# A new last step, and an opening with the maxima of odd launches in other banks, weights turned after the last launch and the constant row filled by GpSimd

### What does this kernel compute?

```python
res = layernorm(x_tok, norm_w, norm_b)
q = einsum('bsc,hcd->bshd', res, Q_W) + Q_b      # k and v in the same way
qk = einsum('bshd,bthd->bhst', q, k) / sqrt(256)
o = einsum('bhst,bthd->bshd', softmax(qk), v)
o = einsum('bshd,hdc->bsc', o, O_W) + O_b + x_tok
m = layernorm(o, ln2_w, ln2_b)
out = gelu(m @ W1.T + b1) @ W2.T + b2 + o
```

### Which lines change?

It touches the two ends of the kernel only; steps 0 to 15 run the same tasks in the same order.

The last step is written out. The residual goes into x1 (image 15 is loaded there again, early) in place of y, the second layernorm's means and variances are summed by TensorE from both channel blocks, without GpSimd's pair sums, O3 comes after the first mean, the gelu is done by halves, and its table is loaded by an earlier gelu of one column.

In the opening image 0 is loaded by halves, VectorE makes the pair sums of its means, GpSimd fills the constant row of k_stack, ScalarE makes the upper parts of the weights, and v's lower part is made between the launches. Odd launches go to the banks of scores_t and pv, and TensorE waits for the maxima of launch i - 2, where it waited for those of launch i - 1. The MLP weights are turned after launch 21 and copied by ScalarE, and the biases that need them are summed after the shift's transpose.

```diff
...
+TAIL = ["SUM3", "O0", "O1", "O2", "MEAN2_0", "O3", "MEAN2_1", "VAR2_0", "VAR2_1"] + [
+    f"{w}_{i}" for w in ("W1", "W2") for i in range(4)]
...
 }
-TURN_WEIGHTS, OTHER_BIASES = 10, 12
+SQUARES_AT, HALVES_AT, V_PARTS_AT = 7, 9, 1
...
     STACK_DMAS = 6 * COL_TILES
...
     def tasks(b):
+        if b == B:
+            return TAIL
...
-        scores_t = psum("scores_t", [P, BANKS_T, HALF])
+        scores_pv = psum("scores_pv", [P, BANKS_T + 1, HALF])
+        scores_t, pv = scores_pv[:, 0:BANKS_T, :], scores_pv[:, BANKS_T, :]
         scores_q = psum("scores_q", [P, BANKS_Q, HALF])
-        pv = psum("pv", [P, HALF])
...
         biases_summed = sem("biases_summed")
...
         gelu_ready = sem("gelu_ready")
...
+        def in_other_banks(n, i):
+
+            return n == 0 and i < LAUNCHES_0 and i % 2 == 1
...
             elif which == 1:
-                eng.wait_ge(x1_loaded, 16 * (b + 3))
+                if b == -2 and h == 0:
+                    eng.wait_ge(first_half_loaded, 16)
+                else:
+                    eng.wait_ge(x1_loaded, 16 * (b + 3))
...
                 wait_used(sp, aux(b, f"W2_{2 * h + KB - 1}"))
-                sp.dma_start(img_out[b - 1][:, :, half[h]], y[:, :, half[h]]).then_inc(out_stored, 16)
-
-            load_image(0, None)
+                sp.dma_start(img_out[b - 1][:, :, half[h]], (x1 if b == B else y)[:, :, half[h]]).then_inc(out_stored, 16)
+
+            sp.dma_start(x1[:, :, half[0]], img[0][:, :, half[0]]).then_inc(first_half_loaded, 16)
+            sp.dma_start(x1[:, :, half[1]], img[0][:, :, half[1]]).then_inc(x1_loaded, 16)
...
             def step(b, par):
-                if has(b, "mlp"):
+                if has(b, "mlp") and b < B:
...
                     load_image(b + 3, b)
+                if b == B - 2:
+                    sp.wait_ge(z1_ready, z1_count(B - 3, HALVES - 1))
+                    sp.dma_start(x1[:], img[B - 1]).then_inc(last_loaded, 16)
...
             step(0, 0)
-            for b in range(1, B + 1):
+            for b in range(1, B):
                 step(b, b % 2)
+            step(B, B % 2)
...
-            def first_layernorm(b):
-                for kind in ("mean", "square"):
+            def first_layernorm(b, kinds):
+                for kind in kinds:
...
-            first_layernorm(-2)
+            first_layernorm(-2, ("square",))
...
                 z_lo(-2, h)
-            first_layernorm(-1)
+            pool.wait_ge(z1_ready, z1_count(-2, HALVES - 1))
+            nc.gpsimd.memset(k_stack[STACK:STACK + 1, :, :], SHIFT_UNIT).then_inc(shift_unit_ready, 1)
+            pool.wait_ge(shift_unit_ready, 1)
+            first_layernorm(-1, ("mean", "square"))
...
                 square_half(-2, 1, h)
+            act.wait_ge(scaled, 1)
+            for name, w in zip("qkv", w_scaled):
+                last = nc.scalar.activation(w_parts[name][0][:], w, ACT.Copy)
+            last.then_inc(parts_ready, 1)
...
                         copy_v(0, int(task[1:]), aux(b, task))
-                if i == 7:
+                if i == SQUARES_AT:
...
                         square_half(-1, 1, h)
-                if i == 9:
+                if i == HALVES_AT:
...
                         z_hi(-1, h)
+            act.wait_ge(weights_turned, 1)
+            for m, w in enumerate((w1t, w2t)):
+                last = nc.scalar.activation(w[:].rearrange("p k c -> p (k c)"), scores_q[:, m, :], ACT.Copy)
+            last.then_inc(turned_copied, 1)
...
                 step(b, b % 2)
+            read_aux("SUM3", B, B % 2)
+            inverse_sum(B, UNITS - 1, B - 1)
+            for h in range(HALVES):
+                square_half(B, 2, h)
+            for h in range(HALVES):
+                inverse_deviation(B, 2, h)
+            nc.scalar.activation(nb[:, 0:1], eps[:, 0:1], ACT.Gelu)
+            for h in range(HALVES):
+                wait_used(act, *[aux(B, f"W1_{2 * h + k}") for k in range(KB)])
+                nc.scalar.activation(hidden[:, :, half[h]], hidden[:, :, half[h]], ACT.Gelu).then_inc(last_gelu, 1)
...
                 dve.wait_ge(scores_q_ready, LAUNCHES * n + i + 1)
-                nc.vector.tensor_reduce(maxima[:, of[0]:of[-1] + 1], scores_q[:, 0:len(of), :], AX.X, ALU.max
+                banks = scores_pv if in_other_banks(n, i) else scores_q
+                nc.vector.tensor_reduce(maxima[:, of[0]:of[-1] + 1], banks[:, 0:len(of), :], AX.X, ALU.max
...
-            def add_to_y(i, bias, made):
+            def add_to_y(i, bias, made, to):
...
                 wait_product(dve, made)
-                nc.vector.scalar_tensor_tensor(y[:, k, half[h]], aux_ps[:, made[0], :], bias[:, k:k + 1], y[:, k, half[h]],
+                nc.vector.scalar_tensor_tensor(to[:, k, half[h]], aux_ps[:, made[0], :], bias[:, k:k + 1], to[:, k, half[h]],
...
                 elif task.startswith("O"):
-                    if task == "O0":
+                    if task == "O0" and b < B:
                         dve.wait_ge(y_loaded, 16 * b)
-                    add_to_y(int(task[1:]), bo, made)
+                    elif task == "O0":
+                        dve.wait_ge(last_loaded, 16)
+                    add_to_y(int(task[1:]), bo, made, x1 if b == B else y)
                 elif task.startswith("W2"):
-                    add_to_y(int(task[3:]), bb2, made)
+                    add_to_y(int(task[3:]), bb2, made, x1 if b == B else y)
...
                 elif task.startswith("MEAN2"):
-                    centre(y, z2, int(task[-1]), made)
+                    centre(x1 if b == B else y, z2, int(task[-1]), made)
...
-            nc.vector.memset(k_stack[STACK:STACK + 1, :, :], SHIFT_UNIT).then_inc(shift_unit_ready, 1)
+            for h in range(HALVES):
+                add_pair(dve, nc.vector.tensor_tensor, -2, "mean", 1, h)
...
             last.then_inc(scaled, 1)
+            for h in range(HALVES):
+                normalise(-2, 1, h)
             dve.wait_ge(scaled, 1)
-            for name, w in zip("qkv", w_scaled):
-                last = nc.vector.tensor_copy(w_parts[name][0][:], w)
-            last.then_inc(parts_ready, 1)
-            for h in range(HALVES):
-                normalise(-2, 1, h)
             dve.wait_ge(parts_ready, 1)
-            for name, w in zip("qkv", w_scaled):
+            for name, w in zip("qk", w_scaled):
...
                 take_max(0, i)
-                if i == TURN_WEIGHTS:
-                    dve.wait_ge(weights_turned, 1)
-                    nc.vector.tensor_copy(w1t[:].rearrange("p k c -> p (k c)"), scores_t[:, 1, :])
-                    nc.vector.tensor_copy(w2t[:].rearrange("p k c -> p (k c)"), pv[:]).then_inc(turned_copied, 1)
-                if i == OTHER_BIASES:
-                    dve.wait_ge(others_summed, 1)
-                    for m, bias in enumerate((bb1, bo)):
-                        nc.vector.tensor_tensor(bias[:], scores_t[:, 0, KB * m:KB * m + KB], bias[:], ALU.add)
-                    for k in range(KB):
-                        last = nc.vector.tensor_scalar(w1t[:, k, :], w1t[:, k, :], lw[:, k:k + 1], None, ALU.mult)
-                    last.then_inc(others_ready, 1)
+                if i == V_PARTS_AT:
+                    nc.vector.tensor_tensor(w_parts["v"][1][:], w_scaled[2], w_parts["v"][0][:], ALU.subtract
+                                            ).then_inc(v_parts_ready, 1)
...
                         normalise(b, 1, int(task[-1]))
+            dve.wait_ge(others_summed, 1)
+            for m, bias in enumerate((bb1, bo)):
+                last = nc.vector.tensor_tensor(bias[:], scores_q[:, BANKS_Q - 1, KB * m:KB * m + KB], bias[:], ALU.add)
+            last.then_inc(others_ready, 1)
+            for k in range(KB):
+                nc.vector.tensor_scalar(w1t[:, k, :], w1t[:, k, :], lw[:, k:k + 1], None, ALU.mult)
...
                 step(b, b % 2)
+            copy_pv(B - 1, UNITS - 1)
+            divide(B, B - 1, UNITS - 1)
+            for task in ("O0", "O1", "O2", "MEAN2_0", "O3", "MEAN2_1"):
+                read_aux(task, B)
+            for h in range(HALVES):
+                normalise(B, 2, h)
+            for task in TAIL[TAIL.index("W1_0"):]:
+                read_aux(task, B)
...
                     kind, which, h = "mean" if task[0] == "M" else "square", int(task[-3]), int(task[-1])
+                    if b == B:
+                        if kind == "mean":
+                            wait_used(pe, *[aux(b, f"O{2 * h + k}") for k in range(KB)])
+                        else:
+                            pe.wait_ge(squared, norms(b, which, h))
+                        src = x1 if kind == "mean" else hidden
+                        for k in range(KB):
+                            last = mm(dst, mean_ones[:], src[:, k, half[h]], k == 0, k == KB - 1)
+                        last.then_inc(aux_ready[bank], 1)
+                        return
...
                 elif task.startswith("W2"):
-                    pe.wait_ge(gelu_ready, n + 1)
```

(55 more changed lines are left out.)

### Where does the old version spend its time?

One profiled execution on the slowest core, in us unless ns is written; L12 is line 12 of the kernel. 1 busy time (PEld: TensorE's weight loads), 2 busy tenths in 40 slices (PEclk: granted clock), 3 DMA queues, 4 the chain that ended last, 5 costly groups with the idle time before them and its releaser, 6 DMA issues.

```text
span 2312.8 us, 32504 instructions
## 1 busy us (share of the span) xinstructions
PE 2175.2 (94%) x12240; PEld 733.9 (32%) x12240; DVE 1729.8 (75%) x1520; ACT 1532.9 (66%) x2613; POOL 1844.1 (80%) x557
## 2 busy tenths in 40 slices
PE   6788999999999999999999999999999999998987
PEld 3222333333233333333333333333333333332223
DVE  7777777777777877777777777777777777776653
ACT  3366676767667676776767677676767767666662
POOL 2288989889798898979989897998989798788810
PEclk9799999999999999999999999999999999999998
DMA  4101112111111211112111111211111121101101
GB/s 104 34 19 29 46 47 64 37 47 47 37 56 46 65 31 53 42 33 65 46 59 30 41 46 47 64 47 53 30 37 55 46 65 28 47 19 37 55 1 54
DMA packets 65737, 104.64 MB, mean 45 GB/s; under 512 B 23856, under 2 KB 24624, under 8 KB 65584
## 3 DMA queue, kind: packets, MB, share of 16 engines
q1 hardware_dynamic: 65584, 102.57, 15.7%
HBM read 35.14 MB, written 16.78 MB: 22 GB/s over the span
## 4 chain that ended last, share of the span: by engine, by line
PE 74%; ACT 10%; DVE 9%; issue 4%; POOL 2%; ACTq 0%; DMA 0%; POOLq 0%; DVEq 0%
PE aux_ps L789 32%; PE scores_t L789 17%; PE pv L789 16%; PE scores_q L789 8%; DVE maxima L644 6%; ACT expo L562 4%; POOL exp_sum L363 1%; ACT pair_sum L489 1%; ACT hidden L567 1%; DVE x L626 1%; ACT L567 1%; ACT L605 1%; DVE z L617 1%; DVE y L673 1%; ACT hidden L482 1%
## 5 line engine op out<-in xcount | busy, mean ns | idle before, releaser
L562 ACT ACTIVATE expo<-scores_t 128x512 f32<-128x512 f32 x2048 | 1150.1, 597 | 521.5 <-PE scores_t L789 508.0
L644 DVE TENSOR_REDUCE maxima<-scores_q 128x3 f32<-128x1536 f32 (+1 forms) x688 | 1200.1, 1744 | 346.0 <-PE scores_q L789 343.2
L363 POOL TENSOR_TENSOR exp_sum<-exp_sum,expo 128x2048 f32<-128x2048 f32 x294 | 1332.2, 4531 | 39.9 <-POOL exp_sum L363 1.8
L789 PE MATMUL scores_t<-q_stack,k_stack 97*128 97x512 f16 x2048 | 703.3, 386 | 45.5 <-ACT expo L562 35.0
L789 PE MATMUL pv<-expo,v_tok 128*32 128x512 f32 x4096 | 549.2, 608 | 0.0
L363 POOL TENSOR_TENSOR exp_sum<-expo 128x2048 f32<-128x2048 f32 x62 | 281.4, 4538 | 271.3 <-PE aux_ps L789 235.9
L789 PEld LDWEIGHTS scores_t<-q_stack,k_stack 97*128 97x128 f16 x2048 | 185.8, 97 | 670.4 <-ACT expo L562 495.7
L789 PE MATMUL scores_q<-k_hi,q_hi 32*128 32x512 f16 x2048 | 272.1, 388 | 51.0 <-DVE maxima L644 46.7
L789 PEld LDWEIGHTS scores_q<-k_hi,q_hi 32*128 32x128 f16 x2048 | 69.9, 91 | 408.2 <-issue 360.2
L789 PE MATMUL aux_ps<-pair_sum,mean_ones 128*128 128x256 f32 x512 | 150.6, 403 | 22.2 <-POOL pair_sum L349 15.0
L789 PE MATMUL aux_ps<-attended,wo 128*128 128x512 f32 x256 | 135.2, 614 | 2.2 <-DVE attended L668 2.2
(11 more groups left out here) (93 smaller groups left out, 1871.4 us busy)
## 6 DMA issues: line engine op xcount, KB each, us to landing
x<-in_x_dram SPq DMA_DIRECT2D x16, 1024.0 KB, 5.1
q_stack<-q_hi SPq DMA_DIRECT2D x256, 64.0 KB, 2.0
k_stack<-k_hi SPq DMA_DIRECT2D x256, 64.0 KB, 2.0
y<-in_x_dram SPq DMA_DIRECT2D x16, 1024.0 KB, 4.9
out_dram<-y SPq DMA_DIRECT2D x32, 512.0 KB, 2.8
k_stack<-k_lo SPq DMA_DIRECT2D x128, 64.0 KB, 2.0
q_stack<-q_lo SPq DMA_DIRECT2D x128, 64.0 KB, 2.0
expo<-in_L_conv_W_dram SPq DMA_DIRECT2D x2, 256.0 KB, 3.3
```

Source lines behind the costliest of these rows:

```text
L363: add(exp_sum[:], first, expo[:, t % RING], ALU.add).then_inc(tiles_added, 1)
L562: nc.scalar.activation(expo[:, s % RING, j, :], scores_t[:, (COL_TILES * s + j) % BANKS_T, :], ACT.Exp, scale=SCALE).then_inc(exp_ready, 1)
L644: nc.vector.tensor_reduce(maxima[:, of[0]:of[-1] + 1], scores_q[:, 0:len(of), :], AX.X, ALU.max).then_inc(max_ready, 1)
L789: return nc.tensor.matmul(dst, lhs, rhs, start=start, stop=stop, skip_group_check=True)
```

### What were the times without the change?

| | before |
|---|---|
| time, median of 3 runs (lowest to highest) | 2313.43 us (2312.2 to 2314.97) |
| the profiled execution's own time | 2314.81 us |
| its span | 2312.8 us |
| mean granted TensorE clock | 0.982 |
| TensorE busy | 2175.2 us, 94% |
| VectorE busy | 1729.8 us, 75% |
| GpSimd busy | 1844.1 us, 80% |
| ScalarE busy | 1532.9 us, 66% |
| share of the chain of waits that ended last: TensorE, ScalarE, VectorE | 74%, 10%, 9% |

### What happened to the run time?

New time over old: 0.9935, so faster.

| | before | after |
|---|---|---|
| time, median | 2313.65 us (4 runs, 2312.2 to 2314.97) | 2297.06 us (4 runs, 2296.0 to 2303.24) |
| profiled execution's own time, span | 2314.81, 2312.8 us | 2296.0, 2293.9 us |
| VectorE busy | 1729.8 us | 1715.3 us |
| mean granted TensorE clock | 0.982 | 0.985 |

The kernel is 16.6 us faster; the ratio is 0.9935, with a 95% interval of 0.9921 to 0.9948. The forecast was 2302 us, with a range of 2296.5 to 2308.

The account below looks back on a forecast made before the run. The ends were taken as serial, so savings there count in full, and the middle as bound by TensorE. Last step 7, launches 5, start -0.5 sum to 11.5 us, so 2302 us, range 2296.5 to 2308.

Parts of the forecast that it names:

- The sum: Whole kernel: 7 us from the last step plus 5 from the launches less 0.5 at the start, 11.5 us in all.
- The last step: Last step's serial chain: 4.2 + 2.0 + 1.3 us go, of which the prediction leaves 7 us.
- The pause for table and gelu: Between W1 and W2 in the last step: the gelu's 4.2 us go, by early table load and halves.
- The slow matmuls behind it: Start of W2 in the last step: without the pause it escapes most of its slow first product, about 1.5 us.
- W1, taken at 0.5 us: W1 in the last step: it escapes part of its slow first product, 0.5 us.
- The layernorm: Last step: pair sum goes, 1.3 us, much of the first half overlaps; means and variances streaming twice the columns return most.
- The launches: Opening, launches of maxima: other banks remove some 4 of VectorE's 13.5 idle us; net 5 us shorter.
- the wait for image 1's variance: Opening, launches: 3.5 us of VectorE's idle time, claimed to stay.
- VectorE's own work in the stretch: Opening, launches: two copies (1.2 us) and w1t's scaling (2.3) leave, v's lower part adds 1.6.
- Behind the join: Opening, after the maxima are joined: bias sums behind the shift may cost 1 us back.
- The start: Opening before the launches: loads issued half a microsecond later, ScalarE's casts cancel v's lower part's saving; 0.5 us longer.
- The other side: Opening: GpSimd's 25 us fill delays launches 5 to 9 by 8 us; 2321 us; chance of slower by over 0.2%: 0.03.

### Why was the prediction right, and where it fell short?

The direction was right, and 2297.06 us lies inside the stated range of 2296.5 to 2308, 0.6 us above its lower end. The main cause of the 16.6 us: both ends of the kernel are serial chains, and the change shortened both, the opening by 12.7 us and the last step by 8.2 in the traces, of which 2.0 were lost in a middle that varies by itself (18.9 us between the two profiled spans). Within the opening the other banks were the largest piece: with them alone put back, the launches of maxima (three score tiles each, reduced by one instruction of VectorE) took 66.5 us in place of 58.5. Within the last step it was the gelu: with it whole and its table not loaded ahead, the step took 39.1 us in place of 32.0.

The sum was short: the two ends became 20.8 us shorter in the traces, where it had 11.5. That the time still fell into the range is in part luck. The middle took 2.0 us more, where the prediction had it unchanged. Some 2.8 of the 20.8 us came from TensorE's clock, which no edit is known to have set: 1.7 in the first product of the last step and 1.1 between the first q product and launch 0.

**The last step: 7 us shorter.** Measured were 8.2, and 8.3 with the old step put back under the new opening. Of both, 1.7 us belong to no edit: the first product of the last step took 3.7 us in the old step, at half clock (2269.36 to 2273.04 before), and 2.1 us in the new one (2258.73 to 2260.79). In two of six kernels the new step had the slow first product too and took 33.7 us in place of 32.0. At equal clock it is 6.5 us shorter, close to the 7.

The mechanism held. The pause for table and gelu between W1 and W2 was 4.2 us. The slow matmuls behind it, taken at 1.5 us, had cost 1.7: W2 took 8.8 us before, its first four matmuls at half clock, and 7.0 after. W1, taken at 0.5 us, was 0.7 us shorter. The layernorm gave nothing: from the start of the step to W1 it was 18.3 us before and 16.8 after, and the first product's clock is all of that, so the longer products for means and variances gave back all that the pair sums had cost. The gelu put back in one piece cost 7.0 us and not 5.9, since six matmuls ran at half clock behind the pause in that run, 2.7 us in all.

The Trainium skill, "ScalarE: Activation LUTs", section "What ACT_TABLE_LOAD costs", has about 1283 ns for the load itself; the traces agree, with 1.28 us each time, and putting it before the last W1 products hid all of it.

**The launches: other banks remove some 4 us of VectorE's idle time, 5 us net.** This is the term that was mis-sized the most. The stretch became 10.6 us shorter. VectorE's idle time between its first reduction and the join (its reduction of all maxima behind the last launch) fell by 7.4 us, from 11.0 to 3.7, and with the banks alone put back it was 11.1 us again (62.50 less 51.37 busy). Against that run, 3.6 us of the idle time that went stood between launches with nothing else in between, which the prediction had seen. Another 2.6 stood in front of lower parts of q and k, where the profile names ScalarE, and 1.2 in the wait for image 1's variance (3.8 us with one set of banks, 2.6 with two), which the prediction had left as it was. It had overlooked that these pieces are one chain: TensorE waited for the maxima, so the next q or k product came late, so ScalarE's upper part came late and VectorE waited for that. A launch without such a product fell from 2.34 us (2.56 at half clock) to 1.66, one with it from 2.56 to 2.33.

VectorE's own work in the stretch also fell by 4.1 us (54.4 to 50.3), where the prediction had 1.9. The banks gave 1.1 of it (51.4 with them put back), since a reduction of 1.75 us that follows directly starts 1.66 us after the one before it. v's lower part takes 0.68 us among the launches and not the 1.64 that the row of before had, since GpSimd is not adding then. Putting the turning of the weights back, beside a single set of banks, showed 3.6 us of work, but only 1.8 us of time.

**Behind the join: the bias sums cost 1 us.** They cost up to 0.9: from the join to the first exponentials' scores it was 2.8 us before and 3.7 after, and the sixteen small matmuls ran at a granted clock of 0.50. In the kernel with the banks alone put back the same code took 3.1.

**The start: 0.5 us longer.** This missed. Launch 0 came 2.05 us earlier. The reading of the chain was right: the scaling of the weights starts when the last small load lands, at 12.78 us in place of 12.51, and ScalarE's casts then stand ahead of its inverse deviations. But the prediction took the scaling at the 3.1 us of its row. It takes 1.67 us when GpSimd does nothing beside it, and with the means two microseconds earlier GpSimd's pair sums end at 12.9 us, as the scaling begins. Two additions of GpSimd's that nothing needed, put beside the scaling, made it 3.82 us long and moved launch 0 to 34.0 us; with the old start put back the scaling took 3.08 us. So an earlier mean, which was not on the chain by itself, paid by moving GpSimd's work out from beside VectorE's. In the trace that is 0.9 us, by which the first q product came earlier (23.23 in place of 24.13); in four other kernels with the same start it came at 23.40 to 24.09. The other 1.1 us lie between the first q product and launch 0, 7.97 us in place of 9.12, at a granted clock of 0.82 in place of 0.67. That part is the clock's and no gain of the change: the five kernels with this start took from 7.97 to 9.10 us for the same work.

**The other side.** The prediction's strongest rival had GpSimd take 25 us for the constant row and hold up the means of image 1. It took 6.9 us, from 25.4 to 32.3, as long as VectorE had (6.9), and the means' sums were done by 34.9, before TensorE came to them at 42.1. The rival's 2321 us also do not follow from its terms: 8 us lost in the launches, 3 in the last step and 4 at the start, on top of 2302, make 2317, and 2321 only if the launches' 5 us of gain are dropped as well.

**Left open.** The middle took 2.0 us more after, with the same work, and between 2165.8 and 2173.2 us in eight profiled executions. In the slowest of them step 0 took 70.9 us from the first exponentials' scores to the third load of an image, at a granted clock of 0.79; in the fastest 66.2 us, at 0.91; but before the change it was 66.0 us, at 0.88, so the granted clock does not account for all of it. That the change moves this on the average was not shown.

### What carries over to other kernels?

In a serial stretch the idle pieces of an engine often belong to one handover: before some are counted as staying, ask whether the engine that the profile names was itself late by the same handover. A second set of banks for results that another engine reads is worth the whole turn-round time per item (0.58 us here at full clock and 0.80 at half), as often as nothing else fills it, and banks whose own use begins later are free for it. A duration in a row holds only with the neighbours it had: an instruction of VectorE between SBUF operands has to be priced by whether GpSimd works beside it.

### What did the runs show of the hardware?

VectorE's scaling of 128x256 f32 from SBUF to SBUF, six in a row, took 1.67 us with GpSimd quiet, 3.08 and 3.10 us with pair sums of GpSimd's beside it for a part of the time, and 3.82 us with two additions beside it. A subtraction with two SBUF operands took 0.68 us alone and 1.64 us beside GpSimd's z_lo. The scaling of w1t, two of the same shape, took 0.61 us with GpSimd quiet and 2.28 beside its pair sums. Reductions from PSUM took 1.75 us in either case. The Trainium skill, "SBUF — State Buffer", section "SBUF: two separate sides", says that GpSimd and a VectorE instruction in a two-port mode or with two SBUF inputs share one pair of ports as an exclusive lock, which whichever instruction starts first holds to its end. The traces agree as far as they go: in the changed kernel the first subtraction began at 19.83 us, just before z_lo at 19.84, and took 0.68 us, the second took 1.64; before the change z_lo began first, and the first took 1.52 us.

A pause of 4.2 us in front of W2 left TensorE at half clock for the first four of sixteen matmuls behind it in two kernels, 1.7 us in all, and for the first six in a third, 2.7 us; without the pause the sixteen matmuls took 7.03 us at full clock. The Trainium skill, "TensorE: Matmul & The Clock Gate", section "Part 1: The HAM clock gate", names the two levels, 1.2 and 2.4 GHz; the matmuls behind the pause show both: they follow each other every 0.85 us at first, at a granted clock of 0.50, and every 0.43 us after that.
